# A four-layer vision model on one core: the first attention's norm moved into the feed-forward before it, expert biases as a matmul, halo ahead of weights, and the end of the program by rows

## The chip, the cores and the metric

The kernel runs on one core of a Trainium2 chip. The metric is the device time of one execution, in microseconds (us); lower is better. Five engines work side by side, each through its own queue of instructions: TensorE (PE: matmuls and transposes; PEld is its loading of weights), VectorE (DVE), ScalarE (ACT), GpSimd (POOL) and SyncE (SP, which here issues the DMAs). Semaphores order them.

## The reference, cut to what matters

x has the shape [4, 64, 48, 48], float32. Each of the four layers adds an attention or convolution and then a feed-forward to x:

```python
x = x + L0_conv(ln_c(x))            # wavelet attention
t = t + L0_ffn(ln_t(t))             # mixture of 8 experts, top 2
x = x + L1_conv(ln_c(x))            # sampling attention: v = Wv x, 216 channels of 3x3 conv of x, Wo
t = t + L1_ffn(ln_t(t))             # mixture of 8 experts
x = x + L2_conv(ln_c(x))            # deformable depthwise conv
t = t + L2_ffn(ln_t(t))             # mixture of 8 experts
x = x + L3_conv(ln_c(x))            # deformable conv
t = t + L3_ffn(ln_t(t))             # router: the tokens with the largest weights get y * w
# ln_c, ln_t: over the 64 channels, eps 1e-6 and 1e-5. In a mixture, for each expert e:
h = gelu(xf @ w1 + b1); y = h @ w2 + b2; acc = acc + we[:, None] * y
```

`we` is the router's probability where the expert is among the top two of the token, and zero elsewhere.

## The kernel before, in words

The 128 partitions are 4 images x 4 bands of 12 rows x 8 bands of 6 columns; each partition holds the 72 pixels of its block as slots. `X` is [128, 72 (+8), 64] and stays in SBUF. A chunk is 8 slots, and there are 9 chunks. The program is a row of stages, each with its own buffers and semaphores; where a stage has semaphores, its end clears them and holds a barrier of all engines (line 52). The stages that matter here are l0f (feed-forward of layer 0), l1a (conv and v of the attention of layer 1), l1w and l1o (the rest of it), l1f (feed-forward of layer 1, with the third layer's pointwise conv in its loop), l2f (feed-forward of layer 2, with sampling), l3a and l3g (last conv and the feed-forward's matmuls), l3s (the router's search) and store.

**`mixture_ffn`** (l0f, l1f, l2f) goes over the chunks. TensorE turns the chunk (two halves), multiplies by the experts' first weights into `ps_hidden` (`up`), ScalarE applies GELU, and for each of the 8 slots TensorE multiplies the hidden values by the second weights of all 8 experts into one bank `ps_expert` of 512 columns (`down`, L1238). VectorE multiplies the bank by the router's weight of each expert (`weigh`, L1065), adds up over the experts (L1091), and after the eighth slot adds the result to `X` (L1103). Between the slots VectorE works on the norm (L997 to L1015) and the router (L1036 to L1059) of later chunks. The experts' second biases are added in l0f and l1f by a matmul of their own for the whole chunk: TensorE transposes the router's weights (`turn_weights`, L1245), ScalarE copies them (`copy_weights`), TensorE multiplies them by a block-diagonal `b2_block` (`biases`, L1249), and VectorE adds that to X:

```python
pe.transpose(ps_bias[0:ROWS, 0:P], weight[:].rearrange("p k e -> p (k e)"), ident[:]).then_inc(s["weight_t"], 1)
pe.matmul(ps_bias, weight_t[:], b2_block[:], start=True, stop=True).then_inc(s["bias"], 1)
dve.tensor_tensor(x, x, ps_bias..., ALU.add).then_inc(s["bias_added"], 1)
```

l2f instead has the biases in two rows, `b2_parts` (high and low part in the split float32 format, F32R), and opens each slot's bank with a matmul of `two_rows` by them (L1233). In l1f the class `PointwiseNext` does the norm of the finished chunk in the loop with `NormOfChunks` (L651): `centre` (sum, scale, subtract), squares on ScalarE, `variance` (sum, scale), a power on GpSimd, and `scale` (multiply).

**`offset_attention`**, stage l1a, has in order: a `LayerNorm` of all of X into `xn` (in `v_halo`'s memory), while TensorE turns the conv's weights (L1663) and ScalarE copies them (L1700); VectorE splits the weights in three passes (L84, L1718, L1719); then `HaloParts` splits the rows of xn on VectorE, turns them on TensorE (L1420) and copies them to `halo_slots` on ScalarE (L1441), with edges copied from neighbours by ScalarE and VectorE (L1461). GpSimd sets the edges to zero first (L1412). TensorE then computes v from the middle tap (L1677) and after that the 3x3 conv. l3a uses the same halo class, with no norm.

**`select`** (l3s) stores the router's weights to DRAM with 16 DMAs (L2555), reads them back to every partition, searches the threshold on VectorE, scales y for all slots (L2628), adds it to X (L2630), and the stage ends. **`store_tokens`** then transposes X for 12 rows on TensorE (L211), copies on ScalarE (L220), and after the last row issues four DMAs to the output (L228).

Of the kernel before, what the change touches and what calls it, by code (L numbers as in the profile page):

```python
# [15 lines left out]
F32 = mybir.dt.float32  # L16
# [13 lines left out]
CH = 8  # L30
# [162 lines left out]

def store_tokens(nc, X, ident, out):
    with Stage(nc, "store") as st:
        oc = st.sb("out_channels", [P, GB, H, W])
        ps = [st.ps(f"channels{n}", [P, BX, GB, NY, NX]) for n in range(2)]
        turned, copied, stored = st.sem("turned"), st.sem("copied"), st.sem("stored")  # L200
        block = st.block()

        @block.tensor
        def _(pe):
            for i in range(BY):
                if i >= 2:
                    pe.wait_ge(copied, i - 1)
                for j in range(BX):
                    for g in range(P // C):
                        h = slice(g * C, (g + 1) * C)  # L210
                        mm = pe.matmul(ps[i % 2][h, j], X[:, i * BX + j, :], ident[:, h], start=True, stop=True)  # L211
                mm.then_inc(turned, 1)

        @block.scalar
        def _(act):
            oc_v = oc[:].rearrange("p t (Y i) (X j) -> p t Y i X j", i=BY, j=BX)
            for i in range(BY):
                act.wait_ge(turned, i + 1)
                for t in range(GB):
                    last = act.activation(oc_v[:, t, :, i], ps[i % 2][:, :, t].rearrange("p j Y X -> p Y X j"), ACT.Copy)  # L220
                last.then_inc(copied, 1)

        @block.sync
        def _(sp):
            sp.wait_ge(copied, BY)
            for b in range(B):
                g, t = divmod(b, GB)
                sp.dma_start(out[b], oc[g * C:(g + 1) * C, t]).then_inc(stored, 16)  # L228
            sp.wait_ge(stored, 16 * B)
# [599 lines left out]

class TableNext:  # L830
# [18 lines left out]
def mixture_ffn(nc, name, X, ident, rev_rank, A, layer, sampling_of=None, points_of=None, table_of=None):  # L849
# [7 lines left out]
    with Stage(nc, name) as st:  # L857
# [5 lines left out]
        ROWS = CH * E_N  # L863
        if sampling_of:
            b2 = st.sb("b2", [P, E_N * C])
            b2_parts = st.sb("b2_parts", [P, E_N * C])
            two_rows = st.sb("two_rows", [P, P])
        else:
            b2_block = st.sb("b2_block", [ROWS, CH * C])
            weight_t = st.sb("weight_t", [ROWS, P])  # L870
# [18 lines left out]
        points = points_of(st, minus_half) if points_of else None  # L889
        NH_BUF = 2 if sampling or points else 4  # L890
# [10 lines left out]
            "xt", "logits", "logits_read", "h", "gelu", "y", "y_read", "added", "weight_t", "weight_copied", "bias", "bias_added")}  # L901
        SHIFT_STEPS, GATE_STEPS = 3, 16
        ps_bias = ps_t[:, 1] if not sampling else None
        if points:
            points.added = s["added"]
# [3 lines left out]
        CONSTS = 1 + (1 if following else 0) + (2 if sampling else 0)  # L909
# [4 lines left out]
        def _(sp):  # L914
# [10 lines left out]
            if sampling:  # L925
                sp.wait_ge(s["zero"], 2)
                for r in (0, LOW_ROW):
                    sp.dma_start(b2[r:r + 1], w("b2").rearrange("e c -> (e c)").unsqueeze(0)).then_inc(s["b2"], 16)
            else:
# [10 lines left out]
        def _(pool):  # L940
# [3 lines left out]
            if sampling:  # L944
                pool.memset(b2[:], 0.0).then_inc(s["zero"], 1)
                pool.memset(two_rows[:], 0.0).then_inc(s["zero"], 1)
                pool.wait_ge(s["zero"], 2)
                pool.memset(two_rows[0:1], 1.0).then_inc(s["const"], 1)
                pool.memset(two_rows[LOW_ROW:LOW_ROW + 1], 1.0).then_inc(s["const"], 1)
            else:  # L950
                pool.memset(b2_block[:], 0.0).then_inc(s["zero"], 1)
# [22 lines left out]
            for i in range(sampled_chunks, NCH):  # L974
                if i + NORM_AHEAD < NCH:
                    root(i + NORM_AHEAD)
                if points and i:
                    points.pool(pool, i - 1)
            if points:
                points.pool(pool, NCH - 1)  # L980
# [5 lines left out]
        def _(dve):  # L986
            NORM_STEPS = 8
# [74 lines left out]
            def combine(i, sample, last_chunk):  # L1062
# [7 lines left out]
                next_steps = points.vector(dve, i - 1) if points and i else ()  # L1070
# [6 lines left out]
                for k in range(CH):  # L1077
# [7 lines left out]
                    if k == CH - 1 and not sampling:  # L1085
                        x = X[:, i * CH:(i + 1) * CH, :]
                        dve.wait_ge(s["bias"], i + 1)
                        dve.tensor_tensor(x, x, ps_bias.rearrange("p (k c) -> p k c", c=C), ALU.add).then_inc(s["bias_added"], 1)
# [12 lines left out]
                if not sampling:  # L1101
                    dve.wait_ge(s["bias_added"], i + 1)
# [16 lines left out]
            if sampling:  # L1119
                dve.wait_ge(s["b2"], 16 * 2)  # L1120
                high = whole[:, 0:E_N * C]
                split(high_part(dve, high, b2[:]))
                split(dve.tensor_copy(b2_parts[:].bitcast(F32R), high))
                low = slice(LOW_ROW, LOW_ROW + 1)
                split(dve.tensor_tensor(b2_parts[low].bitcast(F32R), b2[low], high[low], ALU.subtract))
# [45 lines left out]
            if points:  # L1171
                for step in points.vector(dve, NCH - 1):
                    step()

        @block.tensor
        def _(pe):
            def turn(c, half):

                if half == 0:
                    pe.wait_ge(s["xn"], c + 1)  # L1180
                elif NT_BUF == 1:
                    pe.wait_ge(s["xt"], 2 * c + 1)
                elif c >= 2:
                    pe.wait_ge(s["bias_added"], c - 1)
# [25 lines left out]
            pe.wait_ge(s["split"], 6 if sampling else 3)  # L1210
            pe.wait_ge(s["const"], CONSTS)
            pe.wait_ge(s["w2"], 16)
            if not sampling:
                pe.wait_ge(s["b2"], 16 * CH)
# [12 lines left out]
            def down(i, k):  # L1227
# [4 lines left out]
                if sampling:  # L1232
                    pe.matmul(ps_y[k % 2][:].rearrange("p e c -> p (e c)"), two_rows[:].bitcast(F32R), b2_parts[:].bitcast(F32R), start=True, stop=False)  # L1233
                    for e in range(E_N):
                        mm = pe.matmul(ps_y[k % 2][:, e], hidden[:, e, k * P:(k + 1) * P], w2[:, e], start=False, stop=(e == E_N - 1))  # L1235
                else:
                    for e in range(E_N):
                        mm = pe.matmul(ps_y[k % 2][:, e], hidden[:, e, k * P:(k + 1) * P], w2[:, e], start=True, stop=True)  # L1238
# [1289 lines left out]

def select(nc, X, xn, y, w, tables):

# [178 lines left out]
```

## Time and profile before

| what | value |
|---|---|
| runs, us | 3576.28, 3577.25 (median), 3582.61 |
| profiled execution, us | 3577.41 |
| its span, us | 3575.6 |
| TensorE busy | 2394.2 us (67%), 13288 instructions |
| TensorE loading weights | 1853.1 us (52%) |
| VectorE busy | 2415.5 us (68%), 3186 instructions |
| ScalarE busy | 816.9 us (23%), 1354 instructions |
| GpSimd busy | 1690.4 us (47%), 1494 instructions |

The span is the time from the first to the last instruction of the profiled execution; its own time is a little longer. Busy shares are means over stages that have different limits, so a change in one stage is read from that stage's part of the trace. All times in the rows are in us from the span's start.

### The profile page before, as it was taken

Reading aid. Unit: us, or ns where it says so; the run is one execution under the profiler, and the core shown is the slowest. Engines: PE = TensorE matmul, PEld = TensorE weight load, DVE = VectorE, ACT = ScalarE, POOL = GpSimd, SP = SyncE. Lnnn points to the kernel's source line nnn. Section 1 sums busy time; section 2 is a strip of 40 time slices with the busy share of each in tenths; the row PEclk is TensorE's granted clock in tenths of the full one; section 3 lists DMA queues with packets and bytes.
Section 4 is the critical chain, followed back from the end, with each engine's and each line's share of the span. In section 5 each row is a group of like instructions: output and inputs, shape, how many; then the busy total and the mean of one; then the engine's idle time right before and its main releaser. Section 6 shows DMA issues by size and latency. Waiting matters only on the chain. (4 is left out here: it accounts for less than half of the span.)

```text
span 3575.6 us, 35376 instructions
## 1 busy us (share of the span) xinstructions
PE 2394.2 (67%) x13288; PEld 1853.1 (52%) x13288; DVE 2415.5 (68%) x3186; ACT 816.9 (23%) x1354; POOL 1690.4 (47%) x1494
## 2 busy tenths in 40 slices
PE   2887898697777799745677777776724555444541
PEld 2777787595333689622455444555523444433431
DVE  5992788456999399665566666665656666665665
ACT  1341454203332255300111111112201111111100
POOL 2000000204999001077677777751077777777720
PEclk7995899598999799867788888887855555555555
DMA  1000000011000101133233433331043333333311
GB/s 30 1 1 1 10 1 7 2 25 27 1 0 0 47 14 41 54 104 104 77 110 110 118 106 105 110 90 39 4 119 102 102 102 101 101 102 102 101 46 27
DMA packets 128444, 209.82 MB, mean 59 GB/s; under 512 B 46306, under 2 KB 84858, under 8 KB 127527
## 3 DMA queue, kind: packets, MB, share of 16 engines
q0 software_dynamic: 62208, 169.95, 16.4%
q1 hardware_dynamic: 66087, 37.88, 4.2%
q8 instruction: 94, 1.54, 0.2%
q14 instruction: 55, 0.45, 0.0%
HBM read 179.09 MB, written 26.28 MB: 57 GB/s over the span
## 5 line engine op out<-in xcount | busy, mean ns | idle before, releaser
L2083 POOL DMA_INDIRECT l3g_rows<-l_table,l_index x648 | 627.9, 969 | 196.8 <-issue 195.9
L2083 POOL DMA_INDIRECT l2f_rows<-l_table,l_index x648 | 621.4, 959 | 207.3 <-issue 192.3
L2135 PE MATMUL l2f_ps_sampled<-l2f_rows,ident 128*128 128x512 f32 (+1 forms) x1152 | 416.8, 522 | 187.6 <-DVEq L2147 149.6
L2135 PEld LDWEIGHTS l2f_ps_sampled<-l2f_rows,ident 128*128 128x128 f32 x1152 | 215.5, 223 | 393.0 <-issue 198.9
L1813 POOL TENSOR_TENSOR l1w_point<-l1w_hat_x,l1w_hat_a 128x1296 f32<-128x1296 f32 x100 | 291.8, 2954 | 189.3 <-ACT l1w_hat_x L1772 174.6
L2103 DVE TENSOR_TENSOR l2f_rows<-l2f_rows,l2f_ps_near_weight 128x2304 f32<-128x2304 f32 x72 | 183.8, 2553 | 239.3 <-DMA l2f_rows<-l_table,l_index 237.2
L2109 DVE TENSOR_REDUCE l3g_sampled<-l3g_rows 128x576 f32<-128x2304 f32 x72 | 293.4, 4075 | 2.5
L1856 PE MATMUL l1w_ps_acc<-l1w_part,ident 128*128 128x384 f32 x600 | 232.0, 531 | 90.9 <-DVE l1w_part L1833 87.2
L2405 PE MATMUL l3g_ps_out<-l_taps_w,l3g_sampled_t 128*128 128x64 f32 (+1 forms) x720 | 184.3, 428 | 61.2 <-ACT l3g_sampled_t L2443 61.2
L2397 PE MATMUL l3g_ps_turn<-ident,l3g_sampled 128*128 128x128 f32 (+1 forms) x360 | 94.1, 426 | 192.8 <-DVE l3g_sampled L2109 192.8
L1856 PEld LDWEIGHTS l1w_ps_acc<-l1w_part,ident 128*128 128x128 f32 x600 | 113.4, 201 | 209.2 <-DVE l1w_part L1833 142.9
L2405 PEld LDWEIGHTS l3g_ps_out<-l_taps_w,l3g_sampled_t 128*128 128x128 f32 (+1 forms) x720 | 162.5, 321 | 101.9 <-ACT l3g_sampled_t L2443 81.4
L2103 DVE TENSOR_TENSOR l3g_rows<-l3g_rows,l3g_ps_near_weight 128x2304 f32<-128x2304 f32 x72 | 183.2, 2544 | 46.9 <-DMA l3g_rows<-l_table,l_index 46.4
L1315 ACT ACTIVATE l2f_hidden<-l2f_ps_hidden,l2f_b_t 128x512 f32<-128x512 f32 x144 | 93.5, 685 | 365.5 <-PE l2f_ps_hidden L1225 365.4
L2397 PEld LDWEIGHTS l3g_ps_turn<-ident,l3g_sampled 128*128 128x128 f32 (+1 forms) x360 | 63.5, 210 | 204.0 <-DVE l3g_sampled L2109 157.3
L1844 DVE TENSOR_REDUCE l1w_ps_share<-l1w_point 128x144 f32<-128x1296 f32 x100 | 150.3, 1503 | 5.1 <-POOL l1w_point L1813 5.0
L2410 PE MATMUL l3g_ps_turn<-ident,l3g_parts 128*128 128x128 f32 x72 | 17.7, 428 | 201.4 <-DVE l3g_parts L2503 201.4
L1235 PEld LDWEIGHTS l2f_ps_expert<-l2f_w,l2f_hidden 128*128 128x128 f32 x1152 | 144.8, 197 | 3.7
L1238 PE MATMUL l0f_ps_expert<-l0f_w,l0f_hidden 128*128 128x64 f32 x1152 | 139.7, 276 | 8.8 <-DVE l0f_scaled L1065 7.3
L1238 PEld LDWEIGHTS l1f_ps_expert<-l1f_w,l1f_hidden 128*128 128x128 f32 x1152 | 138.7, 192 | 12.1 <-DVE l1f_scaled L1065 6.0
L1238 PEld LDWEIGHTS l0f_ps_expert<-l0f_w,l0f_hidden 128*128 128x128 f32 x1152 | 135.7, 193 | 14.0 <-DVE l0f_scaled L1065 10.2
L1235 PE MATMUL l2f_ps_expert<-l2f_w,l2f_hidden 128*128 128x64 f32 x1152 | 140.6, 277 | 0.0
(523 smaller groups left out, 5045.9 us busy)
## 6 DMA issues: line engine op xcount, KB each, us to landing
l2f_rows<-l_table,l_index POOLq DMA_INDIRECT x648, 2.8
l3g_rows<-l_table,l_index POOLq DMA_INDIRECT x648
l_table<-l_xp SPq DMA_DIRECT2D x24, 320.0 KB
l_table<-late_xn SPq DMA_DIRECT2D x24, 320.0 KB
l_table<-l1f_next_zeros SPq DMA_DIRECT2D x4, 648.0 KB
load_x_channels<-in_x SPq DMA_DIRECT2D x4, 576.0 KB
v_image<-l_v_halo SPq DMA_DIRECT2D x16, 144.0 KB
out<-store_out_channels SPq DMA_DIRECT2D x4, 576.0 KB
```

Of the source, the lines that this page charges most:

```text
L1235: mm = pe.matmul(ps_y[k % 2][:, e], hidden[:, e, k * P:(k + 1) * P], w2[:, e], start=False, stop=(e == E_N - 1))
L1238: mm = pe.matmul(ps_y[k % 2][:, e], hidden[:, e, k * P:(k + 1) * P], w2[:, e], start=True, stop=True)
L1315: act.activation(hidden[:, e, half * BANK:(half + 1) * BANK], ps_h[e % NH_BUF][:], ACT.Gelu, bias=b1_t[:, e:e + 1])\
L1813: pool.tensor_tensor(point[n % 2][:], hat_x[e][:], hat_a[(q * N + d) % 2][:], ALU.mult).then_inc(s["point"], 1)
L1844: dve.tensor_reduce(share[:, n % 2 * QS * HEADS:(n % 2 + 1) * QS * HEADS], point[n % 2][:].rearrange("p s (h k) -> p (s h) k", k=K2), AX, ...
L1856: mm = pe.matmul(acc[:, i, 0:BX * C], ident[:], part[n % 2][:, i * BX * C:(i + 1) * BX * C], start=(m == 0), stop=(m == NSTEP - 1))
L2083: pool.indirect_dma_start(out=self.rows[s % NBUF][:, k], out_offset=None, in_=self.table, in_offset=bass.IndirectOffsetOnAxis(ap=self.inde ...
L2103: dve.tensor_tensor(rows, rows, w.unsqueeze(2).to_broadcast([P, K2 * CORNERS, C]), ALU.mult).then_inc(self.weighed, 1)
L2109: return dve.tensor_reduce(self.sampled[n % 2][:], self.rows[n][:].rearrange("p k (r c) -> p k c r", c=C), AX, ALU.add)\
L2135: mm = pe.matmul(out, self.ident[:], self.gather.rows[n][:, points, q * C:(q + 1) * C], start=(q == 0), stop=(q == CORNERS - 1))
L2397: mm = pe.transpose(ps_t[k % 2][0:cols.stop - cols.start, m * P:(m + 1) * P], v[:, cols], ident[:])
L2405: mm = pe.matmul(ps_o[k % 2][:, 0:C], vt[k % 2][rows, m], taps_w[rows, m], start=(m == 0), stop=(m == NPAIR - 1))
```

## The change

In `mixture_ffn`, l0f and l1f take l2f's form of the biases (`b2`, `b2_parts`, `two_rows`, a matmul ahead of each slot's `down`), and the weights' transpose, its copy, the matmul for the chunk and VectorE's addition go. l0f gets a `norm_of`: class `NormNext` does the norm that l1a began with, chunk by chunk behind the loop's additions to X, into `early`, a view of `v_halo`, which for that is allocated in a stage of its own around both (without semaphores). In l1a the LayerNorm is gone, the halo stands ahead of the weights on each engine, and the weights' split is waited for only ahead of the conv. The semaphore of the first sampling table is allocated in the stage `late`, so that the stage l2 holds none. In `select_and_store` the router's weights go to DRAM in one DMA, in the order of partitions and slots (`place_row`, the positions used in resolving ties, is reordered to match); y is scaled and added row by row, 12 rows of 6 slots, and TensorE and ScalarE turn and copy each row behind its addition. The four output DMAs stay behind the last row; the store stage is gone.

```diff
+class NormNext:
+    def __init__(self, st, X, xn, minus_half):
+        self.var, self.rstd = (st.sb(n, [P, CH]) for n in ("next_var", "next_rstd"))
+        self.norm = NormOfChunks(st, X, xn, self.var[:], self.rstd[:])
...
+    def pool(self, pool, c):
+        pool.wait_ge(self.var_ready, c + 1)
+        pool.tensor_tensor(self.rstd[:], self.var[:], self.minus_half[:, 0:CH], ALU.pow).then_inc(self.rstd_ready, 1)
+
+    def vector(self, dve, c):
...
+        def centre():
+            dve.wait_ge(self.added, 2 * c + 2)
+            self.norm.centre(dve, c)
+        return centre, variance, scale
 # mixture_ffn
-            else:
-                sp.wait_ge(s["zero"], 1)
-                for k in range(CH):
-                    sp.dma_start(b2_block[k * E_N:(k + 1) * E_N, k * C:(k + 1) * C], w("b2")).then_inc(s["b2"], 16)
+            for r in (0, LOW_ROW):
+                sp.dma_start(b2[r:r + 1], w("b2").rearrange("e c -> (e c)").unsqueeze(0)).then_inc(s["b2"], 16)
...
-                next_steps = points.vector(dve, i - 1) if points and i else ()
+                next_steps = normed.vector(dve, i - 1) if normed and i else ()
                 next_after = dict(zip((1, 4, 7), next_steps))
...
-                    if k == CH - 1 and not sampling:
-                        dve.wait_ge(s["bias"], i + 1)
-                        dve.tensor_tensor(x, x, ps_bias.rearrange("p (k c) -> p k c", c=C), ALU.add).then_inc(s["bias_added"], 1)
...
+                pe.matmul(ps_y[k % 2][:].rearrange("p e c -> p (e c)"), two_rows[:].bitcast(F32R), b2_parts[:].bitcast(F32R), start=True, stop=False)
+                for e in range(E_N):
+                    mm = pe.matmul(ps_y[k % 2][:, e], hidden[:, e, k * P:(k + 1) * P], w2[:, e], start=False, stop=(e == E_N - 1))
...
-                    if not sampling and k == 4:
-                        turn_weights(i, last_chunk)
-                    if not sampling and k == 6:
-                        biases(i)
...
+            if normed and not points:
+                normed.norm.squares(act, NCH - 2)
+                normed.norm.squares(act, NCH - 1)
 # offset_attention, l1a, TensorE
+                halo.tensor(pe)
+                for n, copied in enumerate(halo.copied):
+                    pe.wait_ge(copied, BY // 2)
                 pe.wait_ge(s["w"], 16 * 7)
...
-                halo.tensor(pe)
-                pe.wait_ge(halo.ready, HaloParts.READY)
                 pe.wait_ge(s["w_ready"], 2)
-                pe.wait_ge(s["w_split"], 3)
                 for i in range(BY):
...
+                pe.wait_ge(s["w_split"], 3)
                 for n in range(S):
 # ScalarE: halo.scalar(act) first, ln.scalar gone; VectorE: halo.vector(dve) in place of ln.vector
 # select_and_store
-            for b in range(B):
-                for Y in range(NY):
-                    sp.dma_start(w_dram[b, Y * BY:(Y + 1) * BY].rearrange("i (X j) -> X i j", j=BX), ...)
+            sp.dma_start(w_dram, w).then_inc(s["w_stored"], 16)
...
-            link(dve.tensor_tensor(y, y, sel[:].unsqueeze(2).to_broadcast([P, S, C]), ALU.mult))
-            link(dve.tensor_tensor(X[:, 0:S], X[:, 0:S], y, ALU.add))
+            scale_row(0)
+            for i in range(BY):
+                if i + 1 < BY:
+                    scale_row(i + 1)
+                dve.wait_ge(s["scaled"], i + 1)
+                dve.tensor_tensor(X[:, row], X[:, row], y[:, row], ALU.add).then_inc(s["row"], 1)
```

## Rows read from the trace of the kernel before

**Rows 1.** Windows: stretch, length, busy of PE, PEld, DVE, ACT, POOL, clock, DMA.

```profile
690.00:700.00 10.00, 10.00 (x49) 10.00 (x49) 0.00 (x0) 1.82 (x4) 0.00 (x0) 0.50 0.00 0
720.00:760.00 40.00, 40.00 (x206) 38.28 (x205) 21.19 (x49) 2.27 (x4) 0.00 (x0) 1.00 0.28 50
```

**Rows 2.** Timeline, VectorE, l0f: start, us, operation, [idle before, releaser].

```profile
461.94 0.69 DVE L1103 TENSOR_TENSOR X<-X,l0f_mixed 128x512 f32<-128x512 f32 x1
...
481.93 0.69 DVE L1065 TENSOR_TENSOR l0f_scaled<-l0f_ps_expert,l0f_weight 128x512 f32<-128x512 f32 x1 [1.06 <-PE l0f_ps_expert L1238]
...
484.43 0.23 DVE L1036 TENSOR_TENSOR l0f_prob<-l0f_ps_turn,l0f_gate_b 128x64 f32<-128x64 f32 x1 [0.74 <-PE l0f_ps_turn L1192]
...
488.92 0.69 DVE L1103 TENSOR_TENSOR X<-X,l0f_mixed 128x512 f32<-128x512 f32 x1
```

**Rows 3.** Lines, 400 to 610 us (l0f): busy, mean ns, idle before.

```profile
L1249 PE MATMUL l0f_ps_turn<-l0f_b_block,l0f_weight_t 64*128 64x512 f32 x16 | 9.0, 641 | 0.0
L1088 DVE TENSOR_TENSOR X<-X,l0f_ps_turn 128x512 f32<-128x512 f32 x8 | 5.4, 681 | 0.1
```

**Rows 4.** Waits, 400 to 615 us (l0f): total us, count, longest.

```profile
PE l0f_ps_expert L1238 <- DVE l0f_scaled L1065: 7.3, 8, 1.2
```

**Rows 5.** Timeline, VectorE, one steady chunk of l1f.

```profile
1354.81 0.68 DVE L1103 TENSOR_TENSOR X<-X,l1f_mixed 128x512 f32<-128x512 f32 x1
...
1376.76 0.69 DVE L1065 TENSOR_TENSOR l1f_scaled<-l1f_ps_expert,l1f_weight 128x512 f32<-128x512 f32 x1 [0.74 <-PE l1f_ps_expert L1238]
...
1383.36 0.69 DVE L1103 TENSOR_TENSOR X<-X,l1f_mixed 128x512 f32<-128x512 f32 x1
```

**Rows 6.** Timeline, the last chunk's norm behind l1f's loop.

```profile
1492.82 0.69 DVE L671 TENSOR_REDUCE l1f_next_total<-X 128x8 f32<-128x512 f32 x1
...
1499.65 0.63 ACT L679 ACTIVATE l1f_next_square<-l1f_next_xn 128x512 f32<-128x512 f32 x1
...
1500.31 0.69 DVE L683 TENSOR_REDUCE l1f_next_var<-l1f_next_square 128x8 f32<-128x512 f32 x1 [5.87 <-ACT l1f_next_square L679]
...
1502.95 0.69 DVE L689 TENSOR_TENSOR l1f_next_xn<-l1f_next_xn,l1f_next_rstd 128x512 f32<-128x512 f32 x1 [1.75 <-POOL l1f_next_rstd L780]
```

**Rows 7.** Timeline, the start of l1a.

```profile
619.84 4.51 POOL L1412 MEMSET l1a_halo_slots<- 128x1024 f32 x4 [58.64 <-POOLq L52]
...
625.36 4.71 PE L1663 MATMUL l1a_ps_offsets<-ident,l_offsets 72*64 72x72 f32 x70 [9.13 <-DMA l1a_bias_row<-in_L_conv_attn_b]
...
636.23 0.37 ACT L1700 ACTIVATE l1a_bias<-l1a_ps_bias 128x216 f32<-128x216 f32 x1
...
654.65 2.18 DVE L1718 CAST l1a_packed<-l_offsets 128x1944 fp32r<-128x1944 f32 x1
...
678.87 30.98 PE L1677 MATMUL l1a_ps_halo_turn<-l1a_wv_t,l1a_halo_slots 128*128 128x64 f32 x144 [6.19 <-DVE l1a_halo_slots L1461]
```

**Rows 8.** Timeline, ScalarE, the halo of l3a from first own row to last.

```profile
2492.18 0.81 ACT L1441 ACTIVATE l3a_halo_slots<-l3a_ps_halo_turn 128x768 fp32r<-128x768 f32 x1 [20.04 <-POOL l3a_halo_slots L1412]
...
2503.55 1.67 ACT L1441 ACTIVATE l3a_halo_slots<-l3a_ps_halo_turn 128x768 fp32r<-128x768 f32 x2 [0.24 <-PE l3a_ps_halo_turn L1420]
```

**Rows 9.** Timeline, the start of l1f.

```profile
1212.97 3.02 SPq L932 DMA_DIRECT2D l1f_b_block<-in_L_ffn_b  x8
...
1220.62 0.75 DVE L761 TENSOR_TENSOR l1f_next_spread<-l1f_next_dw_raw,ident 64x576 f32<-64x576 f32 x1 [5.10 <-DMA l1f_next_dw_raw<-in_L_conv_dw_w]
```

**Rows 10.** Timeline, the router's weights and the end of the program.

```profile
3462.70 5.69 SPq L2555 DMA_DIRECT2D router_weights<-l3f_w  x16
...
3477.30 0.06 DVE L2575 MEMSET l3s_key<- 128x1 int32 x1 [9.60 <-DMA l3s_all_w<-router_weights]
...
3539.11 4.96 DVE L2628 TENSOR_TENSOR l3f_y<-l3f_y,l3s_sel 128x4608 f32<-128x4608 f32 x1
...
3550.43 10.94 PE L211 MATMUL store_ps_channels<-ident,X 128*64 128x64 f32 x288 [13.44 <-PEq L52]
...
3561.99 6.10 SPq L228 DMA_DIRECT2D out<-store_out_channels  x4
```

More of the change, by code:

```diff
@@ L900, in mixture_ffn @@
             "gate", "w1", "w2", "b1", "b2", "zero", "b1_t", "b1_copied", "const", "split", "dve", "norm", "var", "rstd", "shifted", "exp", "xn", "turned",
[L901 to L905, printed above, removed]
+            "xt", "logits", "logits_read", "h", "gelu", "y", "y_read", "added")}
+        if normed:
+            normed.added = s["added"]
         sampled_chunks = NCH - AHEAD if sampling else 0
@@ L976, in _ @@
                     root(i + NORM_AHEAD)
[L977 to L980, printed above, removed]
+                if normed and i:
+                    normed.pool(pool, i - 1)
+            if normed:
+                normed.pool(pool, NCH - 1)
             if following:
@@ L1118, in _ @@
             split(dve.tensor_tensor(w1_low[:].bitcast(F32R), w1, high, ALU.subtract))
[L1119 to L1125, printed above, removed]
+            dve.wait_ge(s["b2"], 16 * 2)
+            high = whole[:, 0:E_N * C]
+            split(high_part(dve, high, b2[:]))
+            split(dve.tensor_copy(b2_parts[:].bitcast(F32R), high))
+            low = slice(LOW_ROW, LOW_ROW + 1)
+            split(dve.tensor_tensor(b2_parts[low].bitcast(F32R), b2[low], high[low], ALU.subtract))
             dve.wait_ge(s["b1_t"], 1)
@@ L1170, in _ @@
                 follow(NCH - 1)
-            if points:
-                for step in points.vector(dve, NCH - 1):
+            if normed:
+                for step in normed.vector(dve, NCH - 1):
                     step()
@@ L1209, in _ @@
             pe.wait_ge(s["b1_copied"], 1)
[L1210 to L1211 removed]
+            pe.wait_ge(s["split"], 6)
+            pe.wait_ge(s["const"], 3)
             pe.wait_ge(s["w2"], 16)
[L1213 to L1214 removed]
             def up(c, half, e):
@@ L1343, in chunk @@
                 turned(1)
-                if points and i:
-                    points.norm.squares(act, i - 1)
+                if normed and i:
+                    normed.norm.squares(act, i - 1)
                 if points and i >= 2:
@@ L1350, in chunk @@
                     gelu(i + 1, 0, e)
-                    if not sampling and e == 1:
-                        copy_weights(i)
                     if points and i >= 2 and e == E_N - 3:
@@ L1369, in _ @@
                     points.copy_turned(act, m)
-            if not points and not sampling:
-                copy_weights(NCH - 1)
             if points:
@@ L1692, in _ @@
             def _(act):
+                halo.scalar(act)
                 act.wait_ge(s["w_turned"], 1)
@@ L2546, in select @@
         ps_c = st.ps("digit", [P, 1])
-        s = {n: st.sem(n) for n in ("dve", "w_stored", "w_all", "hit", "digit", "base")}
+        oc = st.sb("out_channels", [P, GB, H, W])
+        ps = [st.ps(f"channels{n}", [P, BX, GB, NY, NX]) for n in range(2)]
+        s = {n: st.sem(n) for n in ("dve", "w_stored", "w_all", "hit", "digit", "base", "scaled", "row", "turned", "copied", "stored")}
         block = st.block()
@@ L2567, in _ @@
                 pe.matmul(ps_c[:], group_ones[:], digit[:], start=True, stop=True).then_inc(s["digit"], 1)
+            for i in range(BY):
+                pe.wait_ge(s["row"], i + 1)
+                if i >= 2:
+                    pe.wait_ge(s["copied"], i - 1)
+                for j in range(BX):
+                    for g in range(P // C):
+                        h = slice(g * C, (g + 1) * C)
+                        mm = pe.matmul(ps[i % 2][h, j], X[:, i * BX + j, :], ident[:, h], start=True, stop=True)
+                mm.then_inc(s["turned"], 1)
+        @block.scalar
+        def _(act):
+            oc_v = oc[:].rearrange("p t (Y i) (X j) -> p t Y i X j", i=BY, j=BX)
+            for i in range(BY):
+                act.wait_ge(s["turned"], i + 1)
+                for t in range(GB):
+                    last = act.activation(oc_v[:, t, :, i], ps[i % 2][:, :, t].rearrange("p j Y X -> p Y X j"), ACT.Copy)
+                last.then_inc(s["copied"], 1)
         @block.vector
```

152 lines of the change are left out of this document (49 added, 103 removed).

## The prediction

> **What bounds the kernel now.** I read the page's busy table and its slices first: TensorE, VectorE and GpSimd are each busy for half to two thirds of the span, in different stages, and no engine limits the whole. So every edit is priced in its own stage, by what the work waits for there. The profiled execution took 3577.41 us (span 3575.6 us); the median of the runs is 3577.25 us, so a sum made on the first stands for the second to 0.2 us. I count 0.2% (7 us) as about what a measurement of this kernel can tell from no change.
>
> Four places are touched. In the first feed-forward (l0f) a steady chunk takes 488.92 - 461.94 = 26.98 us from one addition into X to the next, and VectorE waits in it only 1.06 and 0.74 us, both times for TensorE [rows 2]; TensorE in turn waits 7.3 us in 8 places of the stage for VectorE's reading of an expert bank, 0.9 us a chunk [rows 4]. The two are nearly balanced, and what is added to either lengthens the chunk. The second feed-forward (l1f) already runs the same loop with a norm of the finished chunk in it, at 1383.36 - 1354.81 = 28.55 us [rows 5]; it has more work on TensorE (points), and VectorE waits 0.74 us there. The first attention (l1a) opens with a serial stretch: its first work stands at 619.84 and its v matmuls at 678.87, 59.0 us later [rows 7], because its LayerNorm, the weights' transposes and the halo follow one another. The end is serial too: the scaling of y, the addition, a barrier, the transposes and only then the store's DMAs [rows 10].
>
> **The change part by part.**
>
> *Norm in l0f, on VectorE.* The chunk loses the bias addition, 0.68 us [rows 3], and gains six operations of chunk i-1. Two of them are small; the four of 128x512 or its reduction take 0.69 us each [rows 6], 2.8 in all, with the small ones about 3.3. If VectorE's waits are all absorbed, the period is 26.98 - 1.8 + 3.3 - 0.68 = 27.8 us (+0.8). From the other side: l1f has VectorE's same list and the bias addition as well, and its period without its own 0.74 us of waiting and without the addition is 28.55 - 0.74 - 0.68 = 27.13 (+0.15) [rows 5]. I take +0.5 for each of the six chunks that VectorE paces, +3.0, between ends that are close together. ScalarE gets a wait for the centring, and behind it in its queue stand the GELUs of the next chunk, for which TensorE waits; l1f has the same wait at the same place, and VectorE's wait there ends on TensorE's experts by 0.74 us, not more than before [rows 2, 5], so I charge nothing for it.
>
> *Bias on TensorE.* Each chunk loses two transfers through the bias matmul, 9.0 us in the stage over 8 chunks or 1.12 us (two records of 0.56 us to a matmul), and a transpose of 128 columns, by the same records about 0.1 us [rows 3]. It gains eight matmuls of 512 columns in the split format. The conv of l1a, the same format, finishes 206 records of 432 columns in 40 us at full clock, 0.194 us each [rows 1], so 0.194 x 512/432 = 0.23 us, and 8 x 0.23 = 1.84 us. Net +0.6 us a chunk. In the chunks that VectorE paces this fits into the 0.9 us of waiting; in the three at the ends, which TensorE paces, it is open: +1.5 us. Were there no cover at all, six more chunks would pay 0.6 each, 3.6 us; the first rival goes further.
>
> *The last chunk of the norm.* It can't hide, because the loop has ended. In l1f's tail the centring runs from 1492.82 to 1500.31 - 5.87 = 1494.44, the square takes 0.63, and variance, power and scaling run from 1500.31 to 1502.95 + 0.69 = 1503.64, that is 1.6 + 0.6 + 3.3 [rows 6]; with the small gaps I take 5.7 us, all of it ahead of the stage's end barrier. Sum of l0f: 3.0 + 1.5 + 5.7 = **+10.2** (+7 to +17).
>
> *l1f.* TensorE paces its chunks and gets the same swap, +0.6 at most in each; but it stood still for part of each chunk and no longer waits for the bias addition. I take +0.8 over the stage (0 to +3). Its start gains: SP's eight bias DMAs occupy 3.02 us of its queue and become two, and behind them stands the load for which VectorE's first operation waits 5.10 us [rows 9]; 6/8 of 3.02 = 2.2 us, **-2.2**. The three extra splits of VectorE and the extra memsets of GpSimd fall into the time in which TensorE and the loads of the first chunk are still under way; uncovered the splits would cost three operations of 512 columns at 0.69 us at most [rows 2], 2 us a stage, which stays within the range.
>
> *l1a.* The norm goes, and the halo's rows come first. Then it runs in series: the halo memset 619.84 to 624.35, 4.5 us [rows 7], which ScalarE waits for as it does in the third conv, where from its first own row to the end of its last is 2503.55 + 1.67 - 2492.18 = 13.0 us [rows 8]; then the weights' transposes up to their last copy, 625.36 to 636.60, 11.2 us as before [rows 7], now behind the rows, since they use the same banks. Together 28.8, against 59.0: **-30.1**. The edges of the halo, for which TensorE stands still 6.19 us ahead of the v matmuls [rows 7], lie beside the 11.2 us and cost nothing unless the weights shorten. The DMA of the bias row, which the transposes waited for until 625.36, has landed long before they start. The split of the weights, one pass of which took 2.18 us [rows 7], three of them below 6, moves in front of the conv only: it lies beside the v matmuls (30.98 us). Bounds: if the weights were ready with the edges, 5 us more would be gained (-34.5); ScalarE's share of the edges stands in its queue ahead of its copies of the weights, and should it end behind the 4.71 us of transposes, 1 to 2 less (-28).
>
> The v matmuls run for 31 us at a granted clock of 0.50, that is 1.2 GHz, through unbroken work (690 to 700 us), and the conv behind them at 1.00 [rows 1]; I leave both as they are. The Trainium skill, "TensorE: Matmul & The Clock Gate", Part 1, says that half rate is the state at rest, that sustained activity lifts the clock and that idling brings it down again. This trace doesn't agree for the v stretch, which is busy 10.00 us in 10.00 at 0.50.
>
> *Router weights.* Sixteen DMAs take 5.69 us to issue, and VectorE waits 9.60 us until the table is back on every partition [rows 10]. One DMA leaves 1/16 of that issue: -5.3 at most. The one transfer is longer, and the last of sixteen was short; I take **-4.8** (-3.5 to -5.3).
>
> *The end by rows.* 512 elements take 0.69 us [rows 2] and 4608 take 4.96 [rows 10]: 1.04 ns an element and 0.16 us of fixed cost, so an operation on 384 elements takes 0.56, with the gap between two 0.58. Twenty-four of them from 3539.11 end at 3553.0, against 3549.0 for the two whole ones. Behind the last addition come a row's transposes and copies: the store needed 3561.99 - 3550.43 = 11.56 us for twelve rows, of which TensorE's 10.94 makes 0.91 a row; 11.56 - 11 x 0.91 = 1.5. The out DMAs start at 3554.5 instead of 3561.99, -7.5; a row of VectorE (1.16) is longer than one of TensorE, so these keep up. I take **-7.0** (-4 to -9, if a row pays extra handshakes, or the final row is quicker).
>
> *Barriers.* The stage that kept the first table's semaphore has no barrier any more, the store's goes with its stage, and the clearing moves to the end: 0 net beyond the store's, which is in the -7.0.
>
> Sum: 10.2 + 0.8 - 2.2 - 30.1 - 4.8 - 7.0 = **-33.1**, and 3577.4 - 33.1 = **3544.3 us**.
>
> **Rivals.**
> 1. *l0f goes at l1f's pace.* If the cover of TensorE and VectorE for each other fails, the chunk goes to 28.55 us, +1.57, over seven or eight chunks 11 to 12.5 in place of the 3.0 + 1.5 in the sum: +8, **3552 us**. For it: both engines wait under 2 us in a chunk [rows 2, 4]. Against: l1f has TensorE work that l0f won't have.
> 2. *l1a gains only 20.* Halo and weights share banks and ScalarE, and the copies of the weights are queued behind its edges there. If these wait for VectorE's edges of the rows, and those for GpSimd's memset of v's edges, which starts at the same moment, the 6 us of edges and some 4 of that memset (the halo's own takes 4.51) [rows 7] stand in front of the copies in place of beside them, and 10 us come back: **3554 us**. Against: the third conv shows the halo alone with that memset at 13.0 us [rows 8].
> 3. *The v matmuls run at full clock.* If the transposes ahead of them leave the clock at its upper level, the 30.98 us halve: -15.4 more, **3529 us**. Against: 31 us of unbroken work didn't raise the clock before [rows 1]. That is what the rule of the clock gate page in the Trainium skill would make of it.
> 4. *Slower: the bias matmul runs as the plain form.* If the new matmul of 512 columns took two records of 0.56 us, as the removed one does [rows 3], instead of 0.23, the 144 of them in l0f and l1f would add 144 x (1.12 - 0.23) = 128 us: **3672 us**. The point from which it decides is 33.1/144 = 0.23 more, 0.46 us for each. Against: its operands are cast like those of the conv, whose records I priced.
>
> **How the numbers follow.** The forecast has 0.61 (its own range is 3539 to 3549), rival 1 0.20, rival 2 0.09, rival 3 0.07, rival 4 0.02, and 0.01 is left for an outcome near no change. The bounds of the terms added up give 7 + 0 - 2.2 - 34.5 - 5.3 - 9 = -44 (3533) at one end; at the other rivals 1 and 2 end at 3552 and 3554. The range 3532 to 3557 takes in the forecast and these two, 0.90 of the chance by my count, and leaves out rivals 3 and 4. Faster by over 0.2% 0.97, within it 0.01, slower 0.02.
>
> **What would show it.** In the changed profile: l0f's period between additions at about 27.5 us, and 5.7 us between its last addition and the barrier; the v matmuls some 29 us behind the stage's first memset, at clock 0.50; records of the new bias matmul near 0.23 us; one router DMA and a wait near 5 us ahead of the search; out DMAs some 15.4 us behind the first scaling. A period above 28 us, a clock of 1.00 in v, or bias records above 0.4 us would make the prediction wrong.

## The result, and the profile after

The changed kernel takes 3559.43 us (median of 20 runs, 3555.05 to 3580.34) against 3578.22 us (20 runs): the ratio is 0.9957, interval 0.9945 to 0.9970. By the means it is faster by about 15 us, between 11 and 20, where 33 were forecast, and lies above the range (3532 to 3557). Fourteen of the changed kernel's runs take 3555 to 3562 us and six 3573 to 3580, for a reason that isn't known, so the medians lie further apart (18.8 us) than the means. The profiled execution, one of the fourteen, has a span of 3556.4 us against 3575.6, which is 19.2 us less.

The stretches of the two traces, from one stage's first instruction to the next, against the terms of the prediction:

| stretch | before, us | after, us | difference | forecast |
|---|---|---|---|---|
| up to l0f | 358.4 | 359.7 | +1.2 | 0 |
| l0f | 261.4 | 282.9 | **+21.5** | +10.2 |
| l1a up to the v matmuls | 59.0 | 30.8 | -28.3 | -30.1 |
| v, conv, l1w, l1o | 528.8 | 526.7 | -2.1 | 0 |
| l1f, start to first addition | 61.9 | 60.6 | -1.3 | -2.2 |
| l1f, first to last addition | 222.5 | 224.7 | +2.3 | +0.8 |
| l1f's tail and l2f | 994.6 | 992.4 | -2.2 | 0 |
| l3a | 98.0 | 99.9 | +2.0 | 0 |
| l3g | 878.1 | 879.9 | +1.8 | 0 |
| router weights until the search | 14.6 | 9.1 | -5.5 | -4.8 |
| search | 61.8 | 61.8 | 0 | 0 |
| first scaling of y to the out DMAs | 22.9 | 13.9 | -9.0 | -7.0 |
| out DMAs to the end | 13.6 | 13.9 | +0.3 | 0 |

All but one of the terms that the forecast moved came within 2 us, and the stretches for which it said 0 moved by up to 2.2. Of the 13.9 us that the profiled execution lacks (33.1 less 19.2), l0f holds 11.3. Its windows from one addition into X to the next (length, busy us and count of PE, PEld, DVE, ACT, POOL, granted clock, DMA share, GB/s), after the change:

```profile
409.40:440.70 31.30, 30.21 (x196) 27.75 (x195) 25.68 (x51) 14.79 (x23) 3.27 (x2) 0.89 0.00 1
440.70:471.90 31.20, 29.64 (x194) 27.23 (x193) 25.75 (x52) 14.66 (x23) 3.27 (x2) 0.89 0.01 1
471.90:500.10 28.20, 26.65 (x194) 24.58 (x193) 25.74 (x53) 14.48 (x23) 3.27 (x2) 1.00 0.00 1
500.10:529.80 29.70, 28.17 (x194) 25.78 (x193) 25.73 (x52) 14.63 (x23) 3.27 (x2) 0.94 0.01 1
529.80:557.90 28.10, 26.56 (x194) 24.51 (x193) 25.63 (x52) 14.39 (x23) 3.27 (x2) 1.00 0.00 1
557.90:587.70 29.80, 28.24 (x194) 25.87 (x193) 25.84 (x53) 14.73 (x23) 3.27 (x2) 0.94 0.01 2
```

A chunk takes 28.1 us at best, 26.98 before [rows 2], and 29.7 to 31.4 us in the four where the clock shows less than 1.00. VectorE's busy time is the same 25.7 in all six: it isn't VectorE's work that makes the difference among them. What happens stands in the first of these chunks. VectorE's timeline from its reading of slot 1's bank to that of slot 2's (start, us, operation):

```profile
416.49 0.69 DVE L1043 TENSOR_TENSOR l0f_scaled<-l0f_ps_expert,l0f_weight 128x512 f32<-128x512 f32 x1
...
418.21 0.16 DVE L978 TENSOR_SCALAR l0f_total<-l0f_total 128x8 f32<-128x8 f32 x1
418.40 0.69 DVE L979 TENSOR_TENSOR l0f_xn<-X,l0f_total 128x512 f32<-128x512 f32 x1
419.13 0.69 DVE L634 TENSOR_REDUCE l0f_next_total<-X 128x8 f32<-128x512 f32 x1
419.85 0.17 DVE L635 TENSOR_SCALAR l0f_next_total<-l0f_next_total 128x8 f32<-128x8 f32 x1
420.06 0.69 DVE L636 TENSOR_TENSOR l0x_v_halo<-X,l0f_next_total 128x512 f32<-128x512 f32 x1
420.67 0.68 DVE L1043 TENSOR_TENSOR l0f_scaled<-l0f_ps_expert,l0f_weight 128x512 f32<-128x512 f32 x1
```

The added centring (L634 to L636) stands right behind the centring of the feed-forward's own norm (L978, L979), so VectorE reads the next expert bank only at 420.67, 4.18 us behind the one before. In the kernel before, the same two readings stand 2.63 us apart:

```profile
469.04 0.69 DVE L1065 TENSOR_TENSOR l0f_scaled<-l0f_ps_expert,l0f_weight 128x512 f32<-128x512 f32 x1
...
471.67 0.69 DVE L1065 TENSOR_TENSOR l0f_scaled<-l0f_ps_expert,l0f_weight 128x512 f32<-128x512 f32 x1
```

TensorE's timeline there, after the change:

```profile
418.12 1.89 PE L1201 MATMUL l0f_ps_expert<-l0f_w,l0f_hidden 128*128 128x64 f32 x16
419.85 0.56 PE L1161 MATMUL l0f_ps_turn<-l0f_gate_w,l0f_xt 128*128 128x8 f32 x4
421.50 0.47 PE L1199 MATMUL l0f_ps_expert<-l0f_b_parts,l0f_two_rows 128*128 128x512 f32 x1 [1.09 <-DVE l0f_scaled L1043]
421.80 3.47 PE L1201 MATMUL l0f_ps_expert<-l0f_w,l0f_hidden 128*128 128x64 f32 x16
```

TensorE pauses 1.09 us for that bank, and the sixteen matmuls behind the pause take 3.47 us, where the sixteen at 418.12 took 1.89. Windows of 2 us (columns as above) show at which clock:

```profile
417.00:419.00 2.00, 2.00 (x15) 1.78 (x14) 1.93 (x4) 1.37 (x3) 0.00 (x0) 1.00 0.00 0
419.00:421.00 2.00, 1.41 (x14) 1.32 (x12) 1.90 (x5) 0.60 (x2) 0.00 (x0) 1.00 0.00 0
421.00:423.00 2.00, 1.50 (x8) 1.49 (x8) 1.97 (x3) 0.41 (x1) 0.00 (x0) 0.71 0.00 0
423.00:425.00 2.00, 2.00 (x11) 2.00 (x11) 1.93 (x4) 0.00 (x0) 0.00 (x0) 0.50 0.00 0
425.00:427.00 2.00, 2.00 (x7) 1.61 (x7) 1.79 (x4) 0.69 (x1) 1.26 (x1) 0.50 0.00 0
427.00:429.00 2.00, 2.00 (x10) 1.77 (x9) 1.29 (x3) 1.38 (x2) 0.97 (x2) 0.58 0.00 0
429.00:431.00 2.00, 2.00 (x19) 1.96 (x18) 0.21 (x1) 0.00 (x0) 1.04 (x1) 1.00 0.03 8
```

The granted clock falls from 1.00 (2.4 GHz) to 0.50 (1.2 GHz) right behind the pause and comes back some 7 us later. A pause of 1.09 or 1.10 us stands at this place in all six chunks, and the clock fell behind it in four. That the norm's steps fit by their sum, and that both engines waited before [rows 2, 4], said nothing on whether they fit at this place.

The other parts, in the lines that answer to those of before. First the tail of l0f, and the start of l1a, answering to [rows 6, 7]:

```profile
635.18 0.68 DVE L1075 TENSOR_TENSOR X<-X,l0f_mixed 128x512 f32<-128x512 f32 x1
...
640.93 0.69 DVE L652 TENSOR_TENSOR l0x_v_halo<-l0x_v_halo,l0f_next_rstd 128x512 f32<-128x512 f32 x1 [1.75 <-POOL l0f_next_rstd L805]
...
642.52 4.49 POOL L1355 MEMSET l1a_halo_slots<- 128x1024 f32 x4 [1.62 <-POOLq L52]
642.56 4.66 DVE L84 TENSOR_SCALAR l_offsets<-l0x_v_halo 128x384 int32<-128x384 int32 x1 [0.94 <-PEq L52]
...
649.51 0.81 ACT L1384 ACTIVATE l1a_halo_slots<-l1a_ps_halo_turn 128x768 fp32r<-128x768 f32 x1 [11.25 <-PE l1a_ps_halo_turn L1363]
...
673.28 30.95 PE L1617 MATMUL l1a_ps_halo_turn<-l1a_wv_t,l1a_halo_slots 128*128 128x64 f32 x144 [2.65 <-ACT l1a_bias L1642]
```

The last chunk's norm takes 641.62 - 635.86 = 5.8 us behind the addition, as forecast (5.7). VectorE's first split takes 4.66 us while the memset runs, so ScalarE's first own row starts 7.0 us behind the stage's start and not behind the 4.5 us of the memset; that is the 2 us by which l1a fell short. The v matmuls take 30.95 us as before. And the end, answering to [rows 10]:

```profile
3457.62 0.33 SPq L2492 DMA_DIRECT2D router_weights<-l3f_w  x1
3466.74 0.06 DVE L2534 MEMSET l3s_key<- 128x1 int32 x1 [4.12 <-DMA l3s_all_w<-router_weights]
...
3529.49 0.55 DVE L2599 TENSOR_TENSOR X<-X,l3f_y 128x384 f32<-128x384 f32 x1
3529.96 0.55 DVE L2591 TENSOR_TENSOR l3f_y<-l3f_y,l3s_sel 128x384 f32<-128x384 f32 x1
3530.43 0.55 DVE L2599 TENSOR_TENSOR X<-X,l3f_y 128x384 f32<-128x384 f32 x1
...
3542.47 6.10 SPq L2501 DMA_DIRECT2D out<-l3s_out_channels  x4
```

The wait for the router's weights fell from 9.60 to 4.12 us. The row operations last 0.55 us but follow each other at 0.47, closer than the 0.58 of the forecast.

### The profile page after: what moved, and what is told of

It reads as the page before. It is cut to its first block and busy times, and to the rows that moved or that the text cites. A ratio compares the mean times of both kernels' runs of the same rounds, so it can differ in the third digit from the quotient of the medians.

```text
span 3556.4 us, 35497 instructions
## 1 busy us (share of the span) xinstructions
PE 2397.6 (67%) x13378; PEld 1868.5 (53%) x13378; DVE 2415.2 (68%) x3226; ACT 815.2 (23%) x1341; POOL 1693.7 (48%) x1504
## 5 line engine op out<-in xcount | busy, mean ns | idle before, releaser
L1201 PEld LDWEIGHTS l0f_ps_expert<-l0f_w,l0f_hidden 128*128 128x128 f32 x1152 | 143.5, 196 | 3.8
```

## The experiments

Three theories of l0f's growth were set against each other. Theory A: the place of the added centring makes TensorE pause, and the pauses let its clock fall. Theory B: the new bias matmuls lengthen the chunk. Theory C: VectorE's total is the bound, and the clock falls by chance. Periods below are from one addition into X to the next in l0f, chunks 1 to 6.

**e1, the bias form without the norm.**

```diff
-mixture_ffn(..., norm_of=lambda ffn, minus_half: NormNext(ffn, X, early, minus_half))
+mixture_ffn(...)
 # l1a
+ln = LayerNorm(st, X, xn, 1e-6, lend(2, LNP, C))
+ln.vector(dve, link)        # ln.scalar(act) likewise ahead of the halo, ln.pool(pool) behind it
-halo.vector(dve)
+halo.vector(dve, ln)
```

> The changed kernel with the chunk-by-chunk norm taken out of l0f again and the old LayerNorm put back at the start of l1a (ahead of the halo); the new form of the expert biases, the halo ahead of the weights and the new end stay. Theory A (VectorE's centring behind slot 1 makes TensorE wait, and the waits let its clock fall): without the centring l0f's period between additions to X is 27.0 to 27.4 us, the clock stays at 1.00 in nearly all chunks, and the time from the stage's first GpSimd memset to the last addition is 2 to 5 us above that of before (260.3 us). Theory B (the eight bias matmuls a chunk are what lengthens l0f and unsettles the clock): the period stays at 28 us or more, with several chunks below 0.97, and the same stretch is 12 us or more above before.

(The stretch of before that the text gives as 260.3 is 259.6 us from memset to last addition.) Measured: one run at 3555.55 us; the stretch is 254.8 us, 4.8 below before, and l0f as a whole 257.0 against 261.4. All six periods are 26.45 or 26.46, under what either theory said, and TensorE works in them without a break, at full clock (window of the first):

```profile
409.80:436.30 26.50, 26.50 (x194) 24.51 (x193) 23.07 (x46) 13.82 (x21) 1.64 (x1) 1.00 0.00 1
```

B falls: the bias edit takes 4.4 us off l0f. So all of the growth is the norm's: 282.9 - 257.0 = 25.9 us. In l1a the v matmuls stand 55.5 us behind the start, so the new order (halo ahead of weights, split waited for later) gives 3.5 us there and taking the norm out of l1a 24.8. As made, moving the norm paid nothing: 25.9 for 24.8.

**e2, the same steps at other places.**

```diff
-next_after = dict(zip((1, 4, 7), normed.vector(dve, i - 1)))
+next_after = dict(zip((4, 7), normed.vector(dve, i - 1)))     # centre, variance
+if i >= 2:
+    next_after[2] = normed.vector(dve, i - 2)[2]              # scale
 # ScalarE: squares(i - 1) behind the sixth GELU of the next chunk, not ahead of the first
```

> The changed kernel with l0f's norm steps moved within the chunk: centring behind slot 4, variance behind slot 7, scaling of the chunk before that behind slot 2 (in place of 1, 4, 7), and ScalarE's squares behind its sixth GELU. The same instructions in another order. Theory A: no wait of TensorE for an expert bank above 0.7 us, the clock at 1.00 in all chunks, period 27.3 to 27.8 us, so l0f is 8 to 12 us shorter and the kernel takes about 3549 us in place of 3559. Theory B: the order changes nothing, l0f within 2 us of the changed kernel. Theory C (VectorE's total work is the bound and the clock is chance): the period is 28.1 us still, and l0f gains at most what its dips of clock cost, with dips in some chunks still there.

Measured: 3545.88 us (6 runs), ratio to before 0.9896 (0.9868 to 0.9923). The periods are 27.12 to 27.45, the clock 1.00 in all six, and l0f 271.2 us, 11.7 less. TensorE's waits for a bank last up to 0.88 us in these chunks and 1.00 and 1.09 in the seventh and the last; 0.7 at most was expected. A holds; C's bound of 28.1 us is refuted, since the work is the same. This run moves the variance, the scaling and ScalarE's squares too; e4 and e5 move the centring alone.

```profile
462.00:489.40 27.40, 26.52 (x194) 24.51 (x193) 25.76 (x53) 14.38 (x24) 3.65 (x2) 1.00 0.00 1
```

**e3, one more bank.**

```diff
-NH_BUF = 2 if sampling or points else 4
+NH_BUF = 2 if sampling or points else 3
+NY_BUF = 2 if sampling or points else 3
-pe.wait_ge(s["y_read"], i * CH + k + 1)
+pe.wait_ge(s["y_read"], i * CH + k + 3 - NY_BUF)
+bank = ps_y[k % 2 if sampling else (i * CH + k) % NY_BUF]     # weigh likewise; hidden banks by unit % 3
```

> The changed kernel with three banks for the experts' output and three for the hidden values in l0f (two and four before); the order of VectorE's work is that of the changed kernel. Theory A: TensorE can run one slot further ahead, the wait behind slot 1 is absorbed, the clock stays at 1.00 and l0f is 7 to 11 us shorter. Theory B: no gain, or a loss by the missing hidden bank. Theory C: TensorE's waits go elsewhere, the period stays 28.1 us, and the gain is below 8 us.

Measured: 3541.23 us (6 runs), ratio 0.9885 (0.9858 to 0.9912). With the centring where the change puts it, the periods are 27.29 to 27.33, l0f 267.7 us: 15.2 less, more than the 7 to 11 expected. The six periods give 14.5 of it and the seventh chunk, 24.5 in place of 26.5 us, another 2.0; the first addition comes 1.3 us later. Waits for banks are 1.0 us over all of the loop. ScalarE's squares stand where the change puts them, so they are not by themselves what lengthened the chunk. In one of the six the clock showed 0.88, and its period was 27.31 all the same, so the third bank takes up that too:

```profile
520.77:548.08 27.31, 26.71 (x173) 24.45 (x172) 25.67 (x53) 13.12 (x21) 3.27 (x2) 0.88 0.00 1
```

The longest wait for a bank in that chunk is 0.60 us, and the clock fell 2.5 us behind its end: here it fell without a pause of a microsecond, which theory A doesn't explain.

**e4 and e5, the centring alone in the kernel before, at two places.**

```diff
+if plain and i and k == 1:          # e5: k == 4; plain is l0f
+    dve.wait_ge(s["added"], 2 * i)
+    xlink(dve.tensor_reduce(extra_total[:], X[:, before], AX, ALU.add))
+    xlink(dve.tensor_scalar(extra_total[:], extra_total[:], -1.0 / C, None, ALU.mult))
+    xlink(dve.tensor_tensor(extra[:, before], X[:, before], extra_total..., ALU.add))
```

> The kernel before, with only the three VectorE operations of the centring (1.55 us, into a buffer that nothing reads) added behind slot 1 of each chunk of l0f from the second on; biases in the old form. Theory A: TensorE waits about 1 us more behind slot 1, the period goes to 28 us or more, and in some chunks the clock falls below 0.97. Theory B: the period grows by 1.0 to 1.5 us at most and the clock stays at 1.00 in all but one chunk as before.

> The kernel before with the same three added VectorE operations of the centring as in e4 (into a buffer that nothing reads), but behind slot 4 of each chunk of l0f in place of slot 1: the same work at another place. Theory A (the place makes TensorE wait, and the waits let the clock fall): period 27.5 to 28.6 us, clock 1.00 in nearly all chunks, and the span some 30 us below that of e4 (3611.9 us). Theory C (VectorE's total is what costs, and the clock falls by chance): as in e4, chunks of 29 us and more with clocks of 0.66 to 0.93.

Measured, one run each: e4 3613.66 us, e5 3574.62. The windows of the first three chunks of e4:

```profile
408.20:447.60 39.40, 36.89 (x178) 32.36 (x177) 25.27 (x50) 14.14 (x22) 1.64 (x1) 0.66 0.00 0
447.60:476.90 29.30, 29.30 (x200) 26.29 (x200) 25.23 (x49) 14.48 (x23) 1.64 (x1) 0.93 0.01 1
476.90:508.80 31.90, 29.38 (x189) 26.14 (x188) 25.25 (x51) 14.25 (x23) 1.64 (x1) 0.89 0.00 1
```

and of e5:

```profile
408.60:435.60 27.00, 26.14 (x189) 23.30 (x188) 25.18 (x50) 13.99 (x23) 1.64 (x1) 1.00 0.01 1
435.60:462.50 26.90, 26.03 (x189) 23.20 (x188) 25.12 (x49) 13.89 (x23) 1.64 (x1) 1.00 0.00 1
462.50:489.50 27.00, 26.14 (x189) 23.31 (x188) 25.15 (x50) 14.00 (x23) 1.64 (x1) 1.00 0.01 1
```

The same 1.55 us of VectorE's work costs nothing behind slot 4 (26.96 to 26.98 us, as before) and 2 to 12 us a chunk behind slot 1. Behind slot 4 that is less than the 27.5 to 28.6 us expected: the two readings there stood 1.70 us apart and now stand 3.33 apart. VectorE is busy 25.2 us in both. In e4 TensorE pauses 0.87 and 1.64 us in the first chunk, and the clock then shows 0.50 for some 31 us, into the second chunk:

```profile
420.39 3.23 PE L1248 MATMUL l0f_ps_expert<-l0f_w,l0f_hidden 128*128 128x64 f32 x16 [1.64 <-DVE l0f_scaled L1068]
```

This separates the place from the amount, and it is in the old bias form, so B has no part in it. Over chunks 1 to 6 of the eleven traces, TensorE pauses 1.09 us or more for a bank in 17 of 66 chunks, and the clock fell in 12 of these; in the other 49 it fell once (e3). So most of the falls go with long pauses, and not all.

**e6, the own norm's squares on ScalarE, with e3.**

```diff
-link(dve.tensor_tensor(square[:], xn[:], xn[:], ALU.mult))
+act.wait_ge(s["norm"], 7 * c + 3)
+act.activation(square[:], xn[:], ACT.Square).then_inc(squared, 1)
```

> e3 (three banks for the experts' output in l0f) with one more edit in l0f: the squares of the feed-forward's own norm move from VectorE (0.68 us a chunk) to ScalarE. If VectorE's total sets the period of 27.3 us that both e2 and e3 show, it falls to 26.6 to 26.7, and at most to the 26.45 that TensorE shows in e1; l0f gets 3.5 to 5 us shorter than in e3 and the kernel takes about 3537 us. If TensorE's feed through ScalarE sets it, nothing changes or l0f gets longer, since ScalarE gains work in front of its GELUs.

Measured: 3544.13 us (6 runs), ratio 0.9892 (0.9868 to 0.9916), not better than e3. The periods did fall, to 26.56 to 26.67, so VectorE's work is what sets 27.3 us once TensorE doesn't pause. But the first addition comes 56.3 us behind l0f's start in place of 51.0: the 5 us won in the loop and the seventh chunk are lost ahead of it.

**e7, the memset of the halo's edges behind VectorE's splits**, in l1a and l3a.

```diff
 def pool(self, pool):
+    pool.wait_ge(self.split, BY)
 # ScalarE: the wait for zeroed stands behind the own rows; VectorE waits for it ahead of its edges
```

> The changed kernel with GpSimd's setting of the halo's edges to zero (4.5 us, in l1a and l3a) behind VectorE's last split of the rows in place of ahead of them; ScalarE's and VectorE's edge copies wait for it, their rows don't. If VectorE's first split of 384 elements (4.7 to 5.0 us in the changed kernel, 0.35 alone) is held for the time of that memset, the split takes 0.35 to 0.75 us, the v matmuls come 4 to 6 us earlier behind the stage's start (30.8 us in the changed kernel), and l3a loses 2 to 4 us of 99.9. If the length of that first split has another cause, it stays, and l1a gains at most 2 us; the edges that now wait for the memset may then cost l3a 2 us.

Measured: 3549.14 us (4 runs), ratio 0.9912 (0.9878 to 0.9946). The first split and the v matmuls:

```profile
639.70 0.36 DVE L84 TENSOR_SCALAR l_offsets<-l0x_v_halo 128x384 int32<-128x384 int32 x1 [0.94 <-PEq L52]
...
664.66 30.95 PE L1619 MATMUL l1a_ps_halo_turn<-l1a_wv_t,l1a_halo_slots 128*128 128x64 f32 x144 [2.65 <-ACT l1a_bias L1644]
```

The split takes 0.36 us in place of 4.66, and from it to the v matmuls pass 25.0 us in place of 30.7, -5.8. l3a takes 97.4 in place of 99.9. The memset was what held the split. The gain is more than the 2 us missing in l1a, because ScalarE's rows no longer wait for the memset either, whose 4.5 us the forecast had counted.

**e8 and e9, all together.** e8 is e6 and e7; e9 leaves the squares of the first two chunks, which stand ahead of the loop, on VectorE.

> e6 and e7 together. The edits lie in different stages, so their gains add up: 3541 us of e3 less 3.5 to 5 and less 5 to 9, some 3528 to 3533 us.

> e8 with the squares of the first two chunks' norm, which stand ahead of l0f's loop, left on VectorE. In e6 and e8 the first addition to X came 56.3 us behind the stage's start, against 51.0 in e3: if that is ScalarE's squares in the start, the first addition comes at 51.0 us again, the period stays 26.6 us, and the kernel takes some 5 us less than e8, about 3529 us. If the start is late for another reason, the time is that of e8, 3534 us.

Measured: e8 3534.53 us (6 runs), ratio 0.9866 (0.9842 to 0.9889), a little above what was expected, by the late start that e6 has too. e9 3531.10 us (4 runs), ratio 0.9878 (0.9861 to 0.9894): the first addition is back at 51.0 us and the periods are 26.59 to 26.68, so the late start was ScalarE's squares. In the profiled executions e9 is the shortest of all, 3527.0 us of span against 3534.4 in e8 and 3556.4 after the change; by the runs the two can't be told apart for certain. Both are faster than the kernel before and than the changed one.

```profile
436.10:462.70 26.60, 26.60 (x195) 24.74 (x195) 25.00 (x52) 15.48 (x25) 3.27 (x2) 1.00 0.01 2
```

## Why the prediction was wrong, point by point

- **The step that failed: "I take +0.5 for each of the six chunks that VectorE paces"**, with its sentence that the bias matmuls fit into "the 0.9 us of waiting". The forecast added up VectorE's operations and set them against its waits, as if they could be taken up wherever they stand. The six periods grew by 14.6 us together (178.3 against 163.7), 2.4 a chunk, where 3.0 for all six were forecast. Worked out from the runs: 6 x (27.32 - 26.97) = 2.1 for VectorE's work (e2, e3: the term of the forecast, +0.35 where +0.5 was taken); 6 x (28.14 - 27.32) = 4.9 for the pause of TensorE behind slot 1; and 9.5 for the chunks with a fallen clock, less the 1.9 by which two chunks of before were already longer (1.5 of it in one with a fallen clock), 7.6. The last two had no term. VectorE also didn't pace these chunks before: e5 puts 1.55 us more on it without a change of the period.
- **The cover.** Waits of 1.06 and 0.74 us [rows 2] stood before and behind slot 6's reading, not behind slot 1; TensorE has two banks, so what VectorE does between two readings delays the bank after next. The readings on both sides of the place chosen already stood 2.63 us apart, those behind slot 4 1.70; that was to be read from the same timeline.
- **The clock** was looked at for the v matmuls only, and not for l0f. The Trainium skill, "TensorE: Matmul & The Clock Gate", Part 1, says that idling brings the clock down and that activity lifts it. In l0f the trace agrees with the first in part (1.00 to 0.50 behind four of six pauses of 1.09 us); v, 31 us of unbroken work at 0.50 as before, doesn't agree with the second.
- **Bias form.** Forecast as a loss for TensorE of 0.6 us a chunk; alone it is a gain in l0f, 26.97 to 26.45 us (e1), since it also takes VectorE's addition and the chain of transpose, copy and matmul out of the chunk. In l1f, where it is the only edit in the loop, most periods grew from 28.55 to 29.12, the +0.6 that the swap on TensorE was priced at, in five of eight chunks and not once over the stage; the first fell from 27.90 to 27.31, and all eight together make +2.3 in place of +0.8.
- **The tail of the norm** (5.8 for 5.7), **the router's weights** (-5.5 for -4.8) and **l1a** (-28.3 for -30.1) came as worked out. l1a's missing 1.8 is VectorE's split behind the memset (e7). The third conv hid it in [rows 8], since there VectorE had got its first split through (0.75 us from 2486.64) before the memset began at 2487.67; after the change that split took 5.53 us, and this is l3a's +2.0, which e7 takes away again.
- **The end** gained 9.0 for 7.0: the operations overlap, 0.47 us from one to the next.
- **Sums.** 59.0 less 28.8 is 30.2, not 30.1, and 6/8 of 3.02 is 2.3, not 2.2; neither matters here.
- **Rivals.** The first, l0f at l1f's pace, named the right place and, with a cover that fails, half of the cause. Its price (+1.57 a chunk, 3552 us) was l1f's pace and had no clock in it: at full clock the chunks take 28.14 us against its 28.55, with the falls 29.7 in the mean. That its time lies nearer to the result than the forecast's is in part luck, as neither holds the clock's share. The second didn't happen as told: ScalarE's copies of the weights waited 5.46 us for TensorE, not for the edges. A memset did hold VectorE, but the halo's own, at the first split, and it cost 2 us and not 10. The third and fourth didn't happen: v stayed at 0.50, and in l0f what follows a new bias matmul starts 0.23 to 0.34 us behind it at full clock. The sign for the fourth, records above 0.4 us, came up all the same (0.46 in the mean): the records overlap, so their length wasn't the price.
- **Not explained:** the -2.1 in l1w and l1o, -2.2 in l2f and +1.8 in l3g, in stages without a matching edit. Over the eleven traces of this study l1f's tail with l2f took 992.3 to 997.1 us and l3g 877.8 to 880.1. What makes the clock fall behind some pauses and not behind others stays open too.

## What to carry to other kernels

Where two engines hand banks to each other, added work has to fit between two hand-overs and not only into the sum of the waits: go through the timeline slot by slot and put it where the receiving engine has the most in hand, or add a bank. A pause of TensorE costs more than its length if the clock falls behind it, so look at the granted clock of each loop in short windows, and where a chunk is longer at a lower clock, look for a pause ahead of it. Edits that pay in one stage and cost in another are best priced apart: the moved norm brought nothing as made, and some 15 us over l0f and l1a once the loop had a third bank (e3 against e1).

## What the runs showed of the hardware that was not expected

- Pauses of 1.09 to 1.64 us between stretches of full work were followed by a clock of 0.50: for 3 to 7 us in the changed kernel, for some 31 us in e4. It didn't follow each such pause: the chunk from 471.9 us has the same 1.09 us at the same place and stays at 1.00. Pauses of 0.87 us, one in nearly every chunk of the kernel before, were followed by none. What decides this was not tried.
- VectorE's split of 384 elements took 4.66 us in l1a while GpSimd's four memsets ran, 0.36 us with the memset moved away (e7). The Trainium skill, "SBUF — State Buffer", "Who interferes with whom", says that VectorE in a two-port mode and GpSimd share ports and that the one that issues second blocks for the whole instruction of the other. The trace agrees that the second one waits (the split started 0.04 us behind the memset), and the split waited for all four memsets (4.49 us), not for one.
